# A graph layer: edge counting in groups 153 to 265, weight fetches beside the first column pass, row sums from group 384

### What does this kernel compute?

```python
seg = edge_type * n + dst
agg = segment_sum(x[src], seg, N_REL * n)
cnt = segment_sum(ones, seg, N_REL * n)
mean = agg.reshape(N_REL, n, -1) / maximum(cnt, 1).reshape(N_REL, n, 1)
h1 = einsum('rni,rio->no', mean, W_rel) + x @ W_root + b_rgcn
deg = segment_sum(ones, dst, n) + 1
```

### What was edited?

Counting goes to groups 153 to 265 and row sums to groups 384 to 507. The inverse counts, whose making follows COUNT_END, are ready earlier; GpSimd issues all 362 weight fetches as soon as they are stored, with eight in flight, and only then waits for the stores of "ya" and issues the 362 row fetches alone.

```diff
-    COUNT_AT, COUNT_END = 178, GA - 3
-    SUM_AT, SUM_END = GA + 5, GB - 2
+    COUNT_AT, COUNT_END = 153, 266
+    SUM_AT, SUM_END = GA + 44, GB - 2
...
                 nc.gpsimd.dma_start(scr["count"].bitcast(U16), count[:, :, :].rearrange("p c n -> p (c n)")).then_inc(cst, 16)
+                pool.wait_ge(ivs, 16)
+                pool.nop(nofuse=True)
+                for b in range(NB):
+                    if b >= SLA and b % 2 == 0:
+                        for d in (b - SLA, b - SLA + 1):
+                            pool.wait_ge(vg[d % SLA], 16 * (d // SLA + 1))
+                        pool.nop(nofuse=True)
+                    pool.indirect_dma_start(out=vals[:, b:b + 1], out_offset=None, in_=scr["inv"],
+                                            in_offset=bass.IndirectOffsetOnAxis(table[:, b, 4:5].bitcast(U32), 0)).then_inc(vg[b % SLA], 16)
                 for s, n in enumerate(stored(GA)):
                     pool.wait_ge(yst[s], n)
-                pool.wait_ge(ivs, 16)
                 pool.wait_ge(cst, 16)
                 pool.nop(nofuse=True)
...
                     if b >= SLA and b % G == 0:
                         pool.wait_ge(gp, (b - SLA) // G + 1)
                         pool.nop(nofuse=True)
-                    pool.indirect_dma_start(out=vals[:, b:b + 1], out_offset=None, in_=scr["inv"],
-                                            in_offset=bass.IndirectOffsetOnAxis(table[:, b, 4:5].bitcast(U32), 0)).then_inc(vg[b % SLA], 16)
                     pool.indirect_dma_start(out=fetched(b), out_offset=None, in_=scr["ya"],
```

### Where does the old version spend its time?

How to read it: one execution, slowest core, us unless ns; L and a number is a source line. 1 busy time by engine, 2 the same in 40 slices (tenths; PEclk the granted TensorE clock), 3 DMA queues, 4 the chain that set the end, 5 groups by cost and what they waited for, 6 DMA issues and landing times. The chain is left out here.

```text
span 4082.8 us, 52967 instructions
## 1 busy us (share of the span) xinstructions
PE 3632.1 (89%) x19874; PEld 3130.4 (77%) x19874; DVE 1847.7 (45%) x3849; ACT 1138.4 (28%) x1827; POOL 1679.6 (41%) x1489
## 2 busy tenths in 40 slices
PE   4999999999999999898999989987788667988987
PEld 3778887788788788788888888876676656975667
DVE  5502311135555555355555545557767533403343
ACT  1212321211111121233333433333344313012322
POOL 0388886000000000477777777757767204000014
PEclk9999999999999999999999999999888778985568
DMA  3343445322222222555555555554545422221001
GB/s 110 105 117 91 102 112 152 120 93 96 84 85 85 82 84 76 143 165 168 162 170 164 163 169 162 162 148 144 180 136 147 84 77 68 72 73 59 35 27 65
DMA packets 273109, 463.36 MB, mean 113 GB/s; under 512 B 50002, under 2 KB 144439, under 8 KB 272730
## 3 DMA queue, kind: packets, MB, share of 16 engines
q1 hardware_dynamic: 203478, 310.18, 23.9%
q0 software_dynamic: 69376, 149.80, 14.7%
HBM read 296.80 MB, written 162.67 MB: 113 GB/s over the span
## 5 line engine op out<-in xcount | busy, mean ns | idle before, releaser
L143 PE MATMUL psum<-r_wh,turned_high 128*125 128x512 f32 (+1 forms) x4200 | 1448.5, 345 | 1.5 <-ACT ys L814 1.5
L144 PE MATMUL psum<-r_wl,turned_high 128*125 128x512 f32 (+1 forms) x4200 | 1429.7, 340 | 0.0
L146 PE MATMUL psum<-r_wh,turned_low 128*125 128x512 f32 (+1 forms) x4200 | 1427.4, 340 | 0.0
L143 PEld LDWEIGHTS psum<-r_wh,turned_high 128*125 128x125 f32 x4200 | 792.1, 189 | 100.9 <-ACT ys L814 1.8
L146 PEld LDWEIGHTS psum<-r_wh,turned_low 128*125 128x125 f32 x4200 | 791.2, 188 | 99.5
L144 PEld LDWEIGHTS psum<-r_wl,turned_high 128*125 128x125 f32 x4200 | 791.0, 188 | 97.9
L814 ACT ACTIVATE ys<-psum 125x512 f32<-125x512 f32 x510 | 304.6, 598 | 1626.2 <-PE psum L146 1551.1
L1218 DVE SCALAR_TENSOR_TENSOR yl<-yg,edge_weights,yh 128x512 fp32r<-128x512 f32 (+1 forms) x724 | 415.4, 615 | 456.7 <-ACT yh L785 456.3
L1087 POOL DMA_INDIRECT scratch_table<-records x330 | 433.5, 1314 | 257.7 <-DVE tile_of L1317 156.1
L785 ACT ACTIVATE yh<-yg,edge_weights 128x512 fp32r<-128x512 f32 (+1 forms) x724 | 396.8, 606 | 322.7 <-DMA yg<-scratch_ya,table 190.8
L972 PE MATMUL psum<-yh,sel 128*125 128x512 f32 (+1 forms) x724 | 262.6, 374 | 212.0 <-DVE yl L1218 110.5
(11 more groups left out here) (346 smaller groups left out, 4419.3 us busy)
## 6 DMA issues: line engine op xcount, KB each, us to landing
scratch_ya<-ys SPq DMA_DIRECT2D x340, 250.0 KB
r_raw<-in_L_gnn_W_rel SPq DMA_DIRECT2D x34, 1536.0 KB, 8.9
scratch_yb<-ys SPq DMA_DIRECT2D x170, 250.0 KB
r_raw<-in_L_gnn_W_rel SPq DMA_DIRECT2D x34, 768.0 KB, 7.3
g_bias<-scratch_count SPq DMA_DIRECT2D x20, 322.3 KB
edge_weights<-scratch_inv,table POOLq DMA_INDIRECT x362, 4.2
yg<-scratch_ya,table POOLq DMA_INDIRECT x362, 4.7
yg<-scratch_yb,table POOLq DMA_INDIRECT x362, 4.2
```

Of the source, the lines that this page charges most:

```text
L143: nc.tensor.matmul(o, lh, rh, start=start, stop=False)
L144: nc.tensor.matmul(o, lh, rl, start=False, stop=False)
L146: last = nc.tensor.matmul(o, ll, rh, start=False, stop=stop)
```

### What were the times without the change?

| | before |
|---|---|
| median of 3 runs | 4082.42 us (4080.83 to 4092.05) |
| profiled execution: time, span | 4084.63 us, 4082.8 us |
| TensorE matmul busy | 3632.1 us (89%) |
| VectorE busy | 1847.7 us (45%) |
| ScalarE busy | 1138.4 us (28%) |
| GpSimd busy | 1679.6 us (41%) |
| mean granted TensorE clock | 0.92 |

### Faster or slower?

Change in run time: +2.1%.

| | before | after |
|---|---|---|
| median | 4082.03 us | 4169.6 us (4166.34 to 4178.47, 4 runs) |
| ratio | | 1.0212, 95% interval 1.019 to 1.0235 |
| profiled execution: time, span | 4084.63, 4082.8 us | 4166.34, 4164.5 us |
| TensorE matmul busy | 3632.1 us | 3648.4 us |
| mean granted TensorE clock | 0.92 | 0.92 |

A forecast was written before the change was run, and what follows sets the result against it. TensorE was taken to set the pace, its only large idle time in the second column pass being 99.8 us waiting for rows. 4082 + 58 (36 row sums, 12 counting, 8 clock, 2 first sum) = 4140 us, range 4085 to 4180.

The forecast's parts named there:

- The wait for rows goes: Second column pass: without weight fetches, GpSimd's supply falls from 5.4 to about 2.8 us per superblock, ending that wait.
- The second source: Second column pass: TensorE's wait in groups holding two sums, which grow from 18 to 57.
- The second sum of a group waits 2.1 us: Row sums: 57 x 2.1 = 120 us plus 16 for weight splits; idle 136 us from 99.8, +36 us.
- Counting costs 12 us: Counting: 68 double groups from 22; TensorE waits where nearly full VectorE's weight subtraction falls in, about +12 us.
- The clock costs 8 us: TensorE: more idle time lowers its granted clock a little, +8 us.
- Row fetches begin just when the first sum is due: Start of row sums: weight fetches take about 485 us, so row fetches begin near 1,875 us; +2 us.
- The way by which it would have been faster: Row sums: second sum waits only about 1 us, idle about 60, time about 4050 us; chance of faster 0.12.

### Why the forecast held, and which step was too small

The forecast was 4140 us, slower by 58; measured were 4169.6, slower by 87.6, inside the range of 4085 to 4180. The main cause is the packing, of the row sums first and of the counts second. 181 sums put into 124 groups and not 163 leave 57 groups and not 18 with two sums, and the second sum of a group isn't ready when the first is over, because ScalarE scales its rows only behind the group's eviction. With that one scaling put ahead of the eviction the kernel took 4063.97 us and not 4169.6, less than the 4083.46 us of the kernel before. The sum of the forecast was 36 us for the row sums, 12 for the counting, 8 for the clock and 2 for the first sum. Measured between the two profiled executions, TensorE waited 39.7 us more in the row sums and 27.0 more in the counting, and the same matmuls kept it busy for 16.3 us more.

- **The wait for rows goes.** GpSimd's four fetches per superblock took 5.4 us before, longer than a group with one sum, and with two of them gone rows were to come in time. Right. A group with one sum took 5.42 us on average before and takes 5.18 after; 145 x 0.24 = 35 us came back there. The second source, groups of two, was slowed by late rows before as well: 17 of the 18 averaged 11.31 us, against 9.11 after. With the weight fetches put back beside the row fetches, at the changed places, the kernel took 4261.0 us, 177.5 above the kernel before: that is the price of the changed places while fetches come in pairs, and fetching weights early takes 91.4 us off it.
- **The second sum of a group waits 2.1 us.** Right in kind and in its least size. The shortest group with two takes 8.18 us, one with none 4.26 and with one 5.18; a sum by itself costs 0.92 us, as second it costs 3.0, so 2.1 are lost. The step put +36 us on the idle time of the row sums; the recorded wait grew from 99.8 to 138.8 us, +39, and the stretch by 45.5, of which 5.8 are busy time. Where a weight split comes ahead of the scaling TensorE waits 3.3 us and not 1.8, the 1.5 more that were forecast; such a group takes 10.89 us, 2.7 more than the least, since in 9 of these 11 groups the granted clock also fell to 0.50 behind the wait.
- **Counting costs 12 us.** This is the step that was mis-sized: the stretch with all the counting became 37.4 us longer, 27.0 of them waiting. The place was right, VectorE's weight subtraction, but 12 us for 11 relations was little more than 1 us each. The group with this subtraction takes 9.02 us when it holds two counts, where other groups of two take 5.32, so 3.7 us each; 11 groups are of this kind where two were before, nine more, which makes 33 us. The first counting group took 9.99 us, 4.7 more than a group of two needs. In each of these 12 groups TensorE waits 2.7 us; in seven of them the granted clock fell to 0.50 behind the wait, and those took 9.5 to 10.0 us, the other five 8.2. With one count moved from each of those groups to its neighbour the kernel took 4134.8 us, 34.8 less; with only the counting moved, in the kernel before, it took 4107.3, 23.8 more. The step called VectorE nearly full, which it was not: it was busy for 422.33 of the 620.10 us of the counting groups. It lacked time where it stands idle for 1.84 us on ScalarE and then works 3.36 us, with only one superblock prepared ahead.
- **The clock costs 8 us.** Right in kind, and too small rather than too large. TensorE's busy time grew by 16.3 us for the same matmuls, 10.4 in the counting (granted clock 1.00 before, 0.99 after) and 5.8 in the row sums (0.96 in both, as TensorE had waited there before, too). How much of the 5.8 is clock was not separated. With one count moved out of the groups with the subtraction the waits went, and 8.3 of the 10.4 us with them.
- **Row fetches begin just when the first sum is due.** This was to cost 2 us, and the first sum waits 12.9 us where it waited 10.9 before; but luck had a part in it. The first row fetch starts at 1897.77 and not near 1,875, and the products of group 384 are evicted at 1892.46: the fetches came 23 us later than forecast, and the counting, 25 us longer than forecast, had put off the sum by as much. A small gain of earlier counting is hidden by this: with the counting alone moved, fetches began 20 us ahead of the first sums' group and not 3, and that group took 12.19 us and not 22.07.

The way by which it would have been faster, a second sum that waits 1 us only, needs scaled rows that come early. The order of ScalarE's work forbids it, as the timeline of before already showed at 1757.57 to 1760.75 us. The Trainium skill says of this in "TensorE: Matmul & The Clock Gate" (Architectural detail) that ScalarE's and VectorE's queues are strictly first in, first out; the traces agree: in 56 of the 57 groups the row fetch for the second sum had been issued 10 us or more before the eviction, and fetches land after 3.9 us in the median, yet ScalarE kept to eviction first; moving one call was worth 105.6 us.

GpSimd as the limit of the fetches shows in the same manner. Before, it waited for no other engine from 1700 to 2660 us, only for the 0.30 us between two issues. The Trainium skill, "Perfetto Trace Analysis" (What "DMA-bound" means), calls a kernel bound by the sequencer of its DMAs when the issuing engine's track is solid with DMA slices, which stand for the making of descriptors and not for the data. The trace agrees: 5.37 us per superblock with the fetches in pairs, and 386.2 us of waiting for buffers once half of them had gone.

### What carries over to other kernels?

When fill work is spread over the gaps of a bigger loop, the price of a slot depends on how many pieces share it: look in the trace of before for the few slots that hold two, and read their length against a slot with one. Taking away the bound (here a queue of small fetches) by packing the consumer more tightly can cost more than the bound did; prepare one piece further ahead, or order the shared engine's work so that the second piece isn't behind the first one's clean-up, before packing. And place double slots away from the group in which the preparing engine has its long periodic job. A short wait of TensorE can cost more than its own length, so read its busy time and granted clock beside the wait. The kernel with both repairs, the scaling ahead of the eviction and the counts off the groups with the subtraction, was not run.

### What did the runs show of the hardware?

An indirect fetch costs GpSimd about the same however little it brings: 1043 ns on average for 4 bytes per partition and 1077 ns for 2 KB per partition, and 0.30 us between two of them. So the 362 weight fetches, which bring next to nothing, took 377.6 of the 767.4 us that GpSimd was busy with fetches beside the second pass.

A wait of 1.8 us before the second sum of a group was followed in some groups by a granted clock of 0.50 (1.2 GHz), which made the next products 1.5 us longer (9.72 us for the group, against 8.20), and in others by none.

After the store of the counts (125 x 20 x 660 values of two bytes, 3.3 MB), issued at 1660.42 us in the kernel before, two evictions waited 6.68 and 5.69 us for product stores to give their buffers back, as the timeline of ScalarE before shows:

```profile
1681.30 0.60 ACT L814 ACTIVATE ys<-psum 125x512 f32<-125x512 f32 x1 [6.68 <-DMA scratch_ya<-ys]
1687.58 0.60 ACT L814 ACTIVATE ys<-psum 125x512 f32<-125x512 f32 x1 [5.69 <-DMA scratch_ya<-ys]
```

With the store at 1403 us these two waits are gone. That it was this store and not the other traffic at the turn of the passes was not tried by itself.
